# Low parts of the weights on VectorE in halves, earlier routing of the third batch, another spare buffer, merge steps two tiles apart

### What is the reference?

```python
h = concat([patches @ W + b with class token and positions, txt])      # 4 x 549 x 192
n = layernorm(h)
q, k, v = n @ w_qkv + b_qkv                                            # 12 heads of 16
local = softmax(q k^T / 4) v;  mem = memory @ w_mem + b_mem            # 64 memory keys
h = h + (local + softmax(q mem^T / 4) mem) @ w_out + b_out
x = layernorm(h).reshape(2196, 192)
weights, sel = top_k(softmax(x @ router_w.T), 2)                       # 8 experts
y[token] += weight * (gelu(x @ w1[e]) @ w2[e])    for both choices     # hidden 768
out = h + y
```

### What was edited?

- `low_part` is done in two halves per chunk, all on VectorE; GpSimd has only the scatters and the accumulations, and the low parts no longer wait for scatters.
- In the last batch's attention, merge, gate and routing of the third batch are spread over units 0 to 24 in place of 0 to 39; the weight chunks start at unit 4 in place of 1.
- The rows of the first batch's second choices go into the third batch's rows (`spare`) in place of the fourth's; the wait of the fourth batch's first layer norm for the scatters of the first goes.
- In `merge` and `gate` each step of a tile follows the step before it by two tiles and not one, and the consumer stands ahead of the producer.
- The 8 stores of empty rows are issued by SyncE two at a time ahead of the row loads of tiles 14 to 17, not in one go.

```diff
-    merge = lambda b: [s for t in range(TT + 2) for s in (
-        ([("norm", b * TT + t, l) for l in range(2)] if t < TT else []) +
-        ([("attT", b * TT + t - 1)] if 1 <= t <= TT else []) +
-        ([("proj", b * TT + t - 2)] if 2 <= t else []))]
+    merge = lambda b: [s for t in range(TT + 4) for s in (
+        ([("proj", b * TT + t - 4)] if 4 <= t else []) +
+        ([("attT", b * TT + t - 2)] if 2 <= t < TT + 2 else []) +
+        ([("norm", b * TT + t, l) for l in range(2)] if t < TT else []))]
...
             spread(merge(b - 1) + gate(b - 1), at + (units * (1 + PHASE) - LEAD if b + 1 < B else 0),
-                   at + G * units - (0 if b + 1 < B else 6))
+                   at + (G * units if b + 1 < B else 24))
-    ready = [last + 1 + 2.6 * k for k in range(UP_CHUNKS)] + [last + 1.5 * units, last + 2 * units, last + 2.4 * units]
-    for k in range(EARLY):
-        for lag, s in ((0.0 if k >= 2 else -1.0, ("wload", k)), (3.0, ("whi", k)), (4.0, ("wlo", k))):
-            fill.append((ready[k] + lag, len(fill), s))
+    ready = [last + 4 + 2.5 * k for k in range(UP_CHUNKS)] + [last + x for x in (25, 29.5, 34)]
+    for k, at in enumerate(ready):
+        lag = 3 if at < last + 20 else 4.5
+        for x, s in ((0, ("wload", k)), (lag, ("whi", k)), (lag + 0.7, ("wlo", k, 0)), (lag + 1.2, ("wlo", k, 1))):
+            fill.append((at + x, len(fill), s))
...
-    rest = [tiles(1)[0:1] + [("pads",)]] + [tiles(1)[x:x + 1] for x in range(1, TABLE_STEPS)]
+    rest = [tiles(1)[0:1]] + [tiles(1)[x:x + 1] for x in range(1, TABLE_STEPS)]
...
+        if i >= FIRST_TILES - 6 and i < FIRST_TILES - 2:
+            order += [("pad", x) for x in range(2 * (i - FIRST_TILES + 6), 2 * (i - FIRST_TILES + 7))]
         order += [("xload", i + 2), ("xT2", i + 2)] + (pieces[2 * i] if 2 * i < len(pieces) else [])
...
+        def spare(b):
+            return b - 1 if b else 2
         def second(b, t):
-            return xw[:, (b - 1) % B * TT + t, :]
+            return xw[:, spare(b) * TT + t, :]
...
-                if s[0] == "wlo" and s[1] < EARLY:          # GpSimd
-                    k = s[1]
-                    pool.wait_ge(s_whi, k + 1)
-                    if scattered:
-                        pool.wait_ge(s_scat, scattered)
-                    low_part(pool, k).then_inc(s_wlo, 1)
-                    pool.wait_ge(s_wlo, k + 1)
...
                 elif kind == "ln1":                         # VectorE
-                    if i == NT - TT:
-                        dve.wait_ge(s_scat, 16 * 2 * TT)
                     normalise(i).then_inc(s_xn, 1)
...
                 elif kind == "wlo":
-                    if i >= EARLY:
-                        dve.wait_ge(s_whi, i + 1)
-                        low_part(dve, i).then_inc(s_wlo_late, 1)
+                    dve.wait_ge(s_whi, i + 1)
+                    ins = low_part(dve, i, s[2])
+                    if s[2] == 1:
+                        ins.then_inc(s_wlo if i < EARLY else s_wlo_late, 1)
```

More of the change, by code:

```diff
@@ L128, in plan @@
     maxima = lambda g: [("max", g, t, j) for t in range(TT) for j in range(GH + 1 if t < TT - 1 else 3)] + [("negmax", g)]
-    merge = lambda b: [s for t in range(TT + 2) for s in (
-        ([("norm", b * TT + t, l) for l in range(2)] if t < TT else []) +
-        ([("attT", b * TT + t - 1)] if 1 <= t <= TT else []) +
-        ([("proj", b * TT + t - 2)] if 2 <= t else []))]
+    merge = lambda b: [s for t in range(TT + 4) for s in (
+        ([("proj", b * TT + t - 4)] if 4 <= t else []) +
+        ([("attT", b * TT + t - 2)] if 2 <= t < TT + 2 else []) +
+        ([("norm", b * TT + t, l) for l in range(2)] if t < TT else []))]
     tiles = lambda which: [("tiles", which, x) for x in range(TABLE_STEPS)]
[L134 to L137, removed]
+    gate = lambda b: [("root", b, x) for x in range(ROOT_STEPS)] + [s for t in range(TT + 4) for s in (
+        ([("router", b * TT + t - 4)] if 4 <= t else []) +
+        ([("ln2T", b * TT + t - 2)] if 2 <= t < TT + 2 else []) +
+        ([("ln2", b * TT + t)] if t < TT else []))] + [
             ("top2", b, x) for x in range(TOP2_STEPS)] + [("chances", b), ("rank", b)] + [
@@ L188, in plan @@
     late = range(EARLY, len(CHUNKS))
+    low = lambda k: [("wlo", k, x) for x in range(2)]
     beside = [[("xT2", 0)], [("up", 0), ("gelu", 0)], [("xT2", 1)], [("hid", 0), ("high", 0), ("low", 0), ("whi", late[0])],
-              [("up", 1), ("gelu", 1), ("wlo", late[0])], [("whi", late[1]), ("wlo", late[1])], [("whi", late[2]), ("wlo", late[2])]]
+              [("up", 1), ("gelu", 1)] + low(late[0]), [("whi", late[1])] + low(late[1]), [("whi", late[2])] + low(late[2])]
     for t in range(TT + 2):
@@ L198, in plan @@
         order += beside[t]
-    order += [("root", b, 0), ("whi", late[3]), ("wlo", late[3])] + [("root", b, x) for x in range(1, ROOT_STEPS)]
+    order += [("root", b, 0), ("whi", late[3])] + low(late[3]) + [("root", b, x) for x in range(1, ROOT_STEPS)]
     rounds = [([("ln2", e + t)] if t < TT else []) + ([("ln2T", e + t - 1)] if 1 <= t <= TT else []) +
@@ L439, in drained, with low_part @@
             drain_of(eng, key)
+        def spare(b):
+            return b - 1 if b else 2
         def second(b, t):
-            return xw[:, (b - 1) % B * TT + t, :]
+            return xw[:, spare(b) * TT + t, :]
         def group_rows(j):
             return slice(j * GH, (j + 1) * GH)
-        def low_part(eng, k):
+        def low_part(eng, k, half):
             w, c, n = CHUNKS[k]
[L451 to L457, removed]
+            if w == "w2":
+                x0, x1 = ((0, n // D // 2), (n // D // 2, n // D))[half]
+                blocks = slice(c // D + x0, c // D + x1)
+                raw = w2_raw[:, blocks, 1, :] if k >= EARLY else stage[:, k % 2, x0 * D:x1 * D].rearrange("p (x d) -> p x d", d=D)
+                return eng.tensor_tensor(w2[:, blocks, 1, :], raw, w2[:, blocks, 0, :], ALU.subtract)
+            rows, high, low = (slice(DL, P), w1b, w1b) if w == "w1b" else (slice(0, P), w1a[0], w1a[1])
+            n //= 2
+            c += half * n
+            return eng.tensor_tensor(low[rows, c:c + n], stage[rows, k % 2, half * n:(half + 1) * n], high[rows, c:c + n], ALU.subtract)
         block = ctx.enter_context(nc.Block())
@@ L544, in _ @@
                     sp.dma_start(out[r:r + n, :], h_all[0:n, i, :]).then_inc(s_hst if b < B - 1 else s_hst_last, 16)
-                elif s[0] == "pads":
+                elif s[0] == "pad":
+                    e = s[1]
                     sp.wait_ge(s_pad, 1)
-                    for e in range(NE):
-                        first = sp.value_load(pad[0:1, e:e + 1], min_val=0, max_val=NE * EXP_ROWS - P)
-                        sp.dma_start(slots[bass.ds(first, P), :], empty).then_inc(s_padst, 16)
+                    first = sp.value_load(pad[0:1, e:e + 1], min_val=0, max_val=NE * EXP_ROWS - P)
+                    sp.dma_start(slots[bass.ds(first, P), :], empty).then_inc(s_padst, 16)
                 elif s[0] == "xload":
@@ L605, in accumulate @@
                     in_=yb[:, i % 2, :], in_offset=None, compute_op=ALU.add).then_inc(s_acc, 16)
-            scattered = 0
             for s in ORDER:
-                if s[0] == "wlo" and s[1] < EARLY:
-                    k = s[1]
-                    pool.wait_ge(s_whi, k + 1)
-                    if scattered:
-                        pool.wait_ge(s_scat, scattered)
-                    low_part(pool, k).then_inc(s_wlo, 1)
-                    pool.wait_ge(s_wlo, k + 1)
-                elif s[0] == "scatter":
+                if s[0] == "scatter":
                     b, t = s[1:]
@@ L626, in _ @@
                             in_=src, in_offset=None).then_inc(s_scat if b < B - 1 else s_scat_last, 16)
-                    if b < B - 1:
-                        scattered += 32
                 elif s[0] == "acc":
@@ L1153, in find_slots @@
                 as_column = lambda x: x.rearrange("p (t o) -> p t o", o=1)
-                others = xw[:, (b - 1) % B * TT:((b - 1) % B + 1) * TT, :]
+                others = xw[:, spare(b) * TT:(spare(b) + 1) * TT, :]
                 if step == 0:
@@ L1255, in _ @@
                 kind = s[0]
-                if kind in ("chances", "scatter", "wload", "whi", "swap", "xload", "pads", "up", "gelu", "hid", "high", "down", "result", "acc"):
+                if kind in ("chances", "scatter", "wload", "whi", "swap", "xload", "pad", "up", "gelu", "hid", "high", "down", "result", "acc"):
                     continue
```

### What does the profiler show before the change?

How to read it: one execution, slowest core, us unless ns; L and a number is a source line. 1 busy time by engine, 2 the same in 40 slices (tenths; PEclk the granted TensorE clock), 3 DMA queues, 4 the chain that set the end, 5 groups by cost and what they waited for, 6 DMA issues and landing times.

```text
span 761.9 us, 15102 instructions
## 1 busy us (share of the span) xinstructions
PE 628.0 (82%) x5177; PEld 431.3 (57%) x5178; DVE 454.0 (60%) x1134; ACT 344.2 (45%) x669; POOL 151.0 (20%) x114
## 2 busy tenths in 40 slices
PE   3868999899899945999899787837599499999992
PEld 1532454445455523545455345426489499999992
DVE  3468665667577742658758583715647266556561
ACT  1320265556645621655445466623345144444441
POOL 3000000000000031000005563350023173333432
PEclk9995598989999985989969695878899699999997
DMA  7047002600054000028003344214122343333331
GB/s 217 2 133 90 1 2 103 123 2 2 2 154 71 24 32 15 1 95 131 19 8 127 97 118 110 69 54 148 24 51 40 76 86 57 53 55 54 53 42 15
DMA packets 53208, 48.65 MB, mean 64 GB/s; under 512 B 18881, under 2 KB 49062, under 8 KB 53147
## 3 DMA queue, kind: packets, MB, share of 16 engines
q1 hardware_dynamic: 44208, 39.21, 21.6%
q0 software_dynamic: 8608, 7.56, 6.5%
q10 hardware_dynamic: 330, 1.07, 0.4%
HBM read 31.35 MB, written 16.11 MB: 62 GB/s over the span
## 4 chain that ended last, share of the span: by engine, by line
PE 41%; DMA 19%; DVE 13%; issue 10%; POOL 6%; SPq 5%; ACT 4%; DVEq 0%; POOLq 0%; ACTq 0%
DMA out<-yb,tag 13%; PE rings L805 9%; PE psO L994 7%; PE psS L979 7%; PE rings L951 6%; POOL slots L624 4%; DVE mx L1293 4%; PE psS L805 3%; PE psO L864 3%; SPq L528 3%; DMA slots<-rows,slot 2%; DMA parts_transposed<-partsT 1%; ACT mrow L733 1%; DVE mt L1295 1%; PE rings L810 1%
## 5 line engine op out<-in xcount | busy, mean ns | idle before, releaser
L742 ACT ACTIVATE pr<-psS 128x732 f32<-128x732 f32 x180 | 139.1, 780 | 106.9 <-PE psS L979 106.0
L1293 DVE TENSOR_REDUCE mx<-rings 128x1 f32<-128x512 f32 x192 | 127.8, 686 | 71.0 <-PE rings L951 67.6
L951 PE MATMUL rings<-kst,qst 96*128 96x512 bf16 (+1 forms) x480 | 114.2, 342 | 14.4 <-DMA kst<-parts_transposed 6.6
L624 POOL DMA_INDIRECT slots<-rows,slot x40 | 41.9, 1048 | 396.4 <-DVEq L1174 384.9
L994 PE MATMUL psO<-pr,val 128*32 128x183 f32 x1440 | 102.1, 359 | 5.7 <-ACT oT_odd L750 3.3
L603 POOL DMA_INDIRECT out<-yb,tag x42 | 65.9, 1570 | 163.2 <-ACT yb L660 82.6
L979 PE MATMUL psS<-qst,kst 100*128 100x183 bf16 x720 | 95.0, 263 | 1.7 <-DMA qst<-mrow 1.7
L864 PE MATMUL psO<-w,hTh 128*128 x252 | 85.1, 386 | 7.5 <-issue 6.1
L979 PEld LDWEIGHTS psS<-qst,kst 100*128 100x128 bf16 x720 | 54.5, 103 | 57.0 <-issue 47.0
L654 ACT ACTIVATE hTh<-rings 128x384 fp32r<-128x384 f32 x84 | 36.7, 489 | 84.4 <-PE rings L846 84.4
L951 PEld LDWEIGHTS rings<-kst,qst 96*128 96x128 bf16 (+1 forms) x480 | 38.7, 105 | 46.5 <-DVE mx L1293 12.8
(11 more groups left out here) (208 smaller groups left out, 1079.5 us busy)
## 6 DMA issues: line engine op xcount, KB each, us to landing
parts_transposed<-partsT SPq DMA_DIRECT2D x4, 1440.0 KB, 5.0
kst<-parts_transposed SPq DMA_DIRECT2D x72, 80.0 KB, 3.4
qst<-parts_transposed SPq DMA_DIRECT2D x72, 68.6 KB, 3.4
mx_in<-slots SPq DMA_DIRECT2D x42, 96.0 KB
stage<-in_w SPq DMA_DIRECT2D x5, 768.0 KB, 4.2
stage<-in_w SPq DMA_DIRECT2D x8, 384.0 KB, 5.0
w_raw<-in_w SPq DMA_DIRECT2D x3, 672.0 KB, 8.7
rows<-in_txt SPq DMA_DIRECT2D x4, 384.0 KB, 7.4
```

Source lines behind the costliest of these rows:

```text
L624: pool.indirect_dma_start(out=slots, out_offset=bass.IndirectOffsetOnAxis(ap=slot[0:n, b, c, t:t + 1], axis=0), in_=src, in_offset=None).t ...
L742: act.activation(pr[:, n % 3], psS[:, n % 2, :, 0:2 * QC], ACT.Exp, scale=HD ** -0.5).then_inc(s_exp, 1)
L951: ins = pe.matmul(bank(s + (0,))[r:r + n, c:c + k1 - k0], qst[sl][g % G][0:KQ, x, t * P:t * P + n], kst[sl][g % G][0:KQ, x, k0:k1], start= ...
L1293: ins = dve.tensor_reduce(mx[0:n, g % 2, t, j:j + 1], bank(s + (0,))[0:n, :], AX, ALU.max)
```

### How long did it take before?

| | us |
|---|---|
| median of 3 runs | 764.46 (757.07 to 768.12) |
| the profiled execution / its span | 763.74 / 761.9 |
| TensorE busy in 275-295 us / granted clock there | 2.22 / 0.61 |
| TensorE and VectorE busy in 400-430 us (last batch's attention begins at about 400) | 25.87, 24.33 |
| the same in 430-465 us | 24.26, 24.55 |
| the same in 465-501 us (attention ends at about 501) | 32.11, 14.93 |
| the same in 501-541 us (merge of the last batch) | 18.91, 20.09 |
| the same in 590-628 us | 26.59, 17.04 |
| the same in 628-752 us (124 us, 29 expert tiles) | 119.54, 71.42 |
| VectorE, one 128x384 low part of a hidden tile (L1229), mean | 0.553 |

### Faster or slower?

Change in run time: -4.2%.

The changed kernel took 731.13 us (722.71 to 732.84, 4 runs) against 761.75 us of before beside it: a ratio of 0.9575, with a 95% interval of 0.9483 to 0.9667. It is faster by 30.6 us. The profiled execution took 722.71 us, span 720.9. Medians and ratios here leave out executions more than 1.5% above the fastest of their kernel; the kernels with the low parts back on GpSimd and with the empty rows in one go were profiled in such an execution, and only single stretches are read from those profiles.

The account below looks back on a forecast made before the run. The prediction took the time as a sum of stretches on in-order engines, each held by a different wait. From 764.5 us it subtracted 16, 11, 11 and 5, giving about 721 us, with a range from 704 to 739.

Parts of the forecast that it names:

- Three waits: VectorE's wait for scatters, about 16 us; the gap before the first expert tile, about 11; one long accumulation wait, about 11.
- the last attention: Last batch's attention of about 101 us: taken as unchanged, VectorE the limit in the first 24 units, TensorE in the rest.
- the merge steps: Merge steps in three batches: two tiles between them spare TensorE some waits, about 5 us gained.
- a removed wait for scatters: Second batch's attention: VectorE's 15.81 us wait before the fourth batch's first layer norm goes, about 16 us gained.
- The empty-row stores: Expert tile loads: eight stores delay one accumulation by 14.65 us; issued two at a time, about 11 us gained.
- The gap ahead of the first expert tile: After the last attention: third batch routed by unit 24, so its scatters land long before, about 11 us gained.
- 21 us of low parts on VectorE: Last attention: VectorE gets 11 low parts, about 1.0 us per half, some 21 us, mostly in the first 24 units.
- The forecast's way to no gain: Last attention's first 24 units: exponentials behind chunk loads and VectorE's list, 101 to 145 us, total about 765; within 2%: 0.04.

Follow-up runs that it names:

- the changed kernel again: The changed kernel run once more with nothing edited: 728.78 us, ratio to before 0.9609; its profiled execution took 732.99 us.

### Why was the prediction right, and in which terms it was not?

The forecast was 721 us with a range of 704 to 739, -43 us counted from 764.5; measured were 731.1, -30.6 counted from the 761.75 us of all four runs of before. Three waits were named and sized at 16, 11 and 11 us; they gave 17, 11 and 13. Two further terms were wrong, the last attention (forecast 0, measured 7 to 10 us longer) and the merge steps (forecast 5 us gained, none found), and they are the shortfall.

**The main cause: a removed wait for scatters, about 17 us.** The first batch's second choices lay in a buffer that the fourth batch's first layer norm writes, so VectorE stood for 15.81 us, with the maxima behind it in order, and TensorE was busy for 2.22 of 20 us. With the third batch's rows as the buffer the first chunk there took 18.4 us in place of 35.5, and the changed kernel with the old buffer and its wait put back took 746.3 us against 728.8.

**The empty-row stores, about 13 us: right.** In the kernel before, eight stores in one go kept SyncE's queue for 8.26 us, and the next row load was issued only behind them:

```profile
589.35 8.26 SPq L549 DMA_DIRECT2D slots<-cst  x8
598.39 0.36 SPq L504 DMA_DIRECT2D mx_in<-slots  x1
```

One accumulation waited 14.65 us, and behind it accumulations run at about 4.3 us each until the end, so nothing was given back (134.2 and 134.0 us from the 13th accumulation to the end). With the stores in one go again, the stretch from the first to the 13th accumulation went from 66.7 to 80.1 us.

**The gap ahead of the first expert tile, 11 us: right in size, wrong in its owner.** The forecast put all of it down to routing the third batch by unit 24. The gap fell from 12.1 to 1.2 us, but with the routing spread to unit 39 again it was 5.9 us: about 6 of the 11 come without the earlier routing. By the trace most of these 6 lie at a low part of 3.03 us that GpSimd, in order, had ahead of the scatters in the kernel before. VectorE had written the last rows to scatter by 487.44 us, and the first scatter started 5.1 us later:

```profile
487.06 0.38 DVE L1173 COPY rows<-cst 128x5 int32<-128x5 int32 x2
```

```profile
489.25 3.03 POOL L457 TENSOR_TENSOR w<-stage,w 128x1344 fp32r<-128x1344 f32 x1 [10.79 <-issue]
492.56 1.00 POOL L624 DMA_INDIRECT slots<-rows,slot  x1 [0.28 <-POOL w L457]
```

With the routing over 39 units and no low parts on GpSimd the first scatter started at 463.87 us, 0.3 us behind the last rows. That this low part makes up most of the 6 is read from these lines; no run tried it by itself.

**The last attention, forecast as unchanged: this step failed.** It took 102.7 and 105.9 us in two profiles against 95.5 before (from copy to copy; the forecast's 101 us count from about 400 us). The forecast counted 21 us of low parts on VectorE (they measured 20.0), took VectorE as the limit of the first 24 units and TensorE as that of the rest, and had no term for the granted clock. Windows of the whole attention, in order: before, the changed kernel, the changed kernel again, the routing over 39 units (start and end, length, busy time of TensorE, its weight loads, VectorE, ScalarE, GpSimd, then granted clock, DMA share, GB/s):

```profile
404.98:500.44 95.46, 77.23 (x797) 44.33 (x795) 60.28 (x152) 59.38 (x96) 50.50 (x27) 0.82 0.33 93
380.64:483.36 102.72, 83.64 (x797) 46.69 (x795) 67.00 (x174) 59.38 (x96) 21.87 (x20) 0.80 0.34 93
387.80:493.65 105.85, 87.44 (x797) 48.77 (x795) 67.08 (x174) 59.27 (x96) 21.95 (x20) 0.74 0.33 90
385.42:478.40 92.98, 79.42 (x797) 45.65 (x795) 67.32 (x174) 60.28 (x96) 21.19 (x20) 0.82 0.36 98
```

TensorE stood still for 18.2 us before and for 19.1 and 18.4 us in the changed kernel: in its waits the stretch is unchanged. What grew is its busy time for the same 797 matmuls, by 6.4 and 10.2 us, at a lower granted clock. The equal waits hide two effects that cancel, one from packing the routing and one from the rest of the change. With merge, gate and routing of the third batch spread over 39 units, and the low parts still on VectorE, TensorE stood for 13.6 us, the attention took 93.0 us and the kernel 723.3 us against 728.8. The rest of the change thus saved 4.7 us of waits against before; the low parts off GpSimd, the later weight chunks and the merge distance were not told apart in this. The whole merge, gate and routing in 24 units beside the last maxima then cost 9.7 us in these profiles: 5.5 of waits, and 4.2 of the same matmuls at a lower granted clock. That the waits bring the clock down is not shown; one program's stretches differ by as much between two executions (last section).

The low parts alone do not make the attention long: its first 20 units took 67.0 us in the changed kernel and 44.6 with the looser spread, with 9.4 us of low parts on VectorE in both. VectorE is not full in the long part (26.6 busy of the 40 us from 408 to 448), so it is not the limit by its busy time. TensorE, in order, stands at single steps of VectorE. Its two longest waits for VectorE there, in the changed kernel's list of waits over 381 to 484 us (total, times, longest):

```profile
PE rings L810 <- DVE rows L1082: 5.8, 1, 5.8
...
PE rings L1035 <- DVE both L1136: 2.6, 1, 2.6
```

The first is in the old kernel too (5.6 us there) and with the routing over 39 units (4.4 us); the second, behind the choice of experts, is new. Which of the chain's steps carries the 5.5 us was not separated further.

**Two tiles between merge steps, forecast at 5 us: not found.** With one tile again the kernel took 730.4 us against 728.8 (on another chip; the ratios to before are 0.9642 and 0.9609). The 6.8 us that the third batch's attention lost in the first profile go with the granted clock. Windows of that stretch before, in the changed kernel and with one tile again:

```profile
310.12:404.98 94.86, 87.63 (x845) 50.17 (x844) 64.96 (x169) 49.42 (x101) 0.00 (x0) 0.87 0.28 66
292.60:380.64 88.04, 80.95 (x845) 46.38 (x844) 64.42 (x169) 49.17 (x102) 0.00 (x0) 0.96 0.24 72
300.73:386.01 85.28, 78.22 (x845) 44.90 (x844) 64.18 (x169) 49.04 (x102) 0.00 (x0) 1.00 0.30 74
```

TensorE stood for 7.2, 7.1 and 7.1 us: no wait was spared. The kernel with the routing over 39 units shows the reverse, 95.3 us for this stretch at 0.86, with the same program there as the changed kernel. In the last attention TensorE stood for 21.5 us with one tile, against 19.1 and 18.4 with two; 2 to 3 us may be gained there, which one profile does not show.

Sum as measured in two profiles, before against the changed kernel at 731.2 us of span: -16.7 (buffer), -7.5 and +7.0 (clock for the most part, in two stretches), +10.4 (last attention), -10.4 (gap), -13.5 (stores), which is -30.7 of 30.7. That the two stretches of the clock cancel is luck. The forecast's way to no gain, exponentials held behind chunk loads, did not occur in the changed kernel; it did where the low parts were put back on GpSimd behind the scatters, with 14.5 us of ScalarE waiting and 740.6 us in all.

### What carries over to other kernels?

A buffer that is borrowed from a later stage turns into a wait of that stage; look in the timeline for an in-order engine that stands for a transfer it does not need, and lend from rows that are already dead. Work that is moved earlier to close a gap is paid for where it lands, even on an engine that is not full: here 5.9 us gained ahead of the first accumulation cost about 10 us of attention, and the kernel with the looser spread was the faster one by 5.5 us. A stretch can keep its waits and still grow: split its length into TensorE's busy and standing time and read the granted clock before a cause is named. Before a few microseconds are put down to an edit, compare a stretch of the same program in two executions.

### What did the runs show of the hardware?

GpSimd's low parts held some of VectorE's small steps. In the kernel before, GpSimd and VectorE at the same time:

```profile
451.86 3.46 POOL L453 TENSOR_TENSOR w1b<-stage,w1b 64x1536 fp32r<-64x1536 f32 x1 [4.57 <-ACT w1b L782]
455.51 3.43 POOL L453 TENSOR_TENSOR w1b<-stage,w1b 64x1536 fp32r<-64x1536 f32 x1 [0.19 <-ACT w1b L782]
```

```profile
453.33 2.02 DVE L1072 TENSOR_SCALAR ve<-mv 128x5 f32<-128x5 f32 x1
455.38 0.17 DVE L1073 TENSOR_SCALAR rn<-ve 128x5 int32<-128x5 int32 x1
455.59 3.38 DVE L1074 TENSOR_SCALAR rstd<-rn 128x5 int32<-128x5 int32 x1
```

Steps on 5 columns last until GpSimd's instruction ends (455.3 and 458.9 us); with the low parts on VectorE the same steps took 0.15 and 0.17 us, and with the low parts put back on GpSimd three other small steps lasted 3.41, 3.14 and 1.84 us. The Trainium skill, "SBUF — State Buffer", section "SBUF: two separate sides", says that GpSimd and certain VectorE instructions share a pair of ports under an exclusive lock and the later one blocks; this trace agrees, with 3.38 us for a step of 0.17.

A stretch of the same program in which TensorE was busy for 10.04 and 10.05 of 12 us had a granted clock of 0.79 in one execution and 1.00 in another, and the next stretch, busy throughout, stayed at 0.62 in the first (the levels are 1.2 and 2.4 GHz). It cost 7 us, and what the engine had done before does not tell the two apart in these rows: in the 20 us ahead it was busy for 18.89 us at 1.00 in both.
